# Graph layer with routed experts: sums of h in 256-column products, f16 gate, wide slot marks, an earlier w1 split and unread products in the routing tail

**Trace summary.** How to read it: one execution, slowest core, us unless ns; L and a number is a source line. 1 busy time by engine, 2 the same in 40 slices (tenths; PEclk the granted TensorE clock), 3 DMA queues, 4 the chain that set the end, 5 groups by cost and what they waited for, 6 DMA issues and landing times. The chain is left out here.

```text
span 1465.4 us, 38251 instructions
## 1 busy us (share of the span) xinstructions
PE 1331.1 (91%) x12056; PEld 907.9 (62%) x12058; DVE 1275.0 (87%) x2481; ACT 943.8 (64%) x2189; POOL 654.9 (45%) x654
## 2 busy tenths in 40 slices
PE   4798898967999999999999999999994799899985
PEld 3455555535566666666666666666662688889984
DVE  7999999997889999999999999999977487867774
ACT  4588787774666666666676666666663657465653
POOL 4557553062234333333433343433331577776575
PEclk8899999988999999999999999999997799999998
DMA  9211111000011111121111111111112343352320
GB/s 296 55 40 45 50 43 32 29 30 2 3 57 53 36 36 36 36 71 36 36 36 36 37 70 36 36 36 36 59 54 98 124 136 105 115 161 77 92 62 17
DMA packets 61415, 89.43 MB, mean 61 GB/s; under 512 B 10412, under 2 KB 40750, under 8 KB 61313
## 3 DMA queue, kind: packets, MB, share of 16 engines
q1 hardware_dynamic: 49999, 67.18, 13.9%
q0 software_dynamic: 11328, 21.23, 5.1%
HBM read 62.89 MB, written 35.01 MB: 67 GB/s over the span
## 5 line engine op out<-in xcount | busy, mean ns | idle before, releaser
L1521 PE MATMUL bank<-reg_b,reg_a 128*128 128x512 f16 x2401 | 636.5, 379 | 0.7 <-ACT reg_a L1139 0.7
L1139 ACT ACTIVATE reg_a<-bank 128x392 f16<-128x392 f32 x784 | 370.5, 497 | 214.2 <-PE bank L1515 212.8
L1734 DVE TENSOR_TENSOR reg_c<-iota_v,reg_c 128x2048 f16<-128x2048 f16 (+1 forms) x298 | 407.7, 1383 | 20.7 <-PE bank L1515 13.4
L1515 PEld LDWEIGHTS bank<-reg_a,reg_c 128*128 128x128 f16 x3136 | 213.8, 99 | 140.0 <-issue 6.6
L809 POOL COPY key_deg<-deg_k 128x1 f32 (+1 forms) x49 | 94.6, 1930 | 439.6 <-DVE reg_c L1871 439.6
L1521 PEld LDWEIGHTS bank<-reg_b,reg_a 128*128 128x128 f16 x2401 | 193.7, 97 | 117.1 <-issue 1.4
L1515 PE MATMUL bank<-reg_a,reg_c 128*128 128x98 f16 x3136 | 262.1, 208 | 4.4 <-issue 1.8
L1734 DVE TENSOR_TENSOR reg_a<-iota_h,reg_c 128x1568 f16<-128x1568 f16 x196 | 216.0, 1102 | 0.0
L1394 PE MATMUL bank<-reg_w,xnT_t 128*128 128x512 f16 x588 | 140.8, 391 | 6.5 <-DVE xnT_t L1805 5.7
L1691 PE MATMUL bank<-w_hi,hid_hi 128*128 128x256 f32 (+1 forms) x368 | 108.2, 294 | 11.5 <-DVE w_lo L2215 6.2
L1693 PE MATMUL bank<-w_hi,hid_lo 128*128 128x256 f32 (+1 forms) x368 | 105.5, 287 | 0.0
(11 more groups left out here) (344 smaller groups left out, 2548.8 us busy)
## 6 DMA issues: line engine op xcount, KB each, us to landing
reg_b<-in_L_ffn_w SPq DMA_DIRECT2D x16, 1024.0 KB, 5.0
tok_rows<-reg_e SPq DMA_DIRECT2D x24, 512.0 KB, 3.7
xnT_rows<-xnT_t SPq DMA_DIRECT2D x25, 256.0 KB, 2.0
x_t<-in_x SPq DMA_DIRECT2D x24, 256.0 KB
xnT_t<-xnT_rows SPq DMA_DIRECT2D x24, 256.0 KB, 2.9
out<-reg_e SPq DMA_DIRECT2D x24, 256.0 KB
reg_a<-in_x SPq DMA_DIRECT2D x1, 3072.0 KB, 25.4
reg_a<-in_x SPq DMA_DIRECT2D x1, 2560.0 KB, 14.3
```

Source lines behind the costliest of these rows:

```text
L1139: return a.activation(AT[k].rearrange("p h (w t) -> p h w t", w=2)[:, :, :, s * GROUP:(s + 1) * GROUP], tile_ps[bk][:, 0:GROUP * 2 * NB].r ...
L1515: ins = t_.matmul(tile_ps[bk][:, i * 2 * NB:(i + 1) * 2 * NB], lo_ring[c][:, s % CG * GROUP + i, :], hi_ring[c][:, s % CG * GROUP + i, :], ...
L1521: ins = t_.matmul(agg_ps[k][:, :], AT[k][:, h, :], h_all[:, h, :], start=(first and h == 0), stop=False)
L1734: return v_.tensor_tensor(out.rearrange("p t (v u) -> p t v u", u=2), iota.rearrange("p (v u) -> p v u", u=2).unsqueeze(1).to_broadcast(sh ...
```

**Old kernel.**

- median of 3 runs: 1465.63 us (1464.9 to 1466.82)
- the profiled execution's own time: 1466.71 us
- its span: 1465.4 us
- TensorE matmul busy: 1331.1 us (91%), 12,056 instructions
- VectorE busy: 1275.0 us (87%)
- ScalarE busy: 943.8 us (64%)
- GpSimd busy: 654.9 us (45%)
- 900 to 1080 us (aggregation): TensorE 180.00, VectorE 172.21, ScalarE 121.22 of 180 us, granted clock 1.00
- 1120 to 1140 us (tail): TensorE 3.30, VectorE 12.00, ScalarE 3.92 of 20 us, granted clock 0.50
- 1140 to 1160 us: TensorE 16.79 of 20 us, granted clock 0.71

**Computes.**

```
xn  = layernorm(x)                                  # x: 6250 x 256, f32
h   = xn * rsqrt(deg_out)                           # graph part
agg = segment_sum(h[src], dst) * rsqrt(deg_in)
g   = relu(agg @ W + b);  g = g / max(norm(g), 1e-12)
x   = x + g + mix(xn)                               # mix: 8 heads of k^T v, instance-normed k and v
xn2 = layernorm(x)
logits = xn2 @ gate_w + gate_b                      # 8 experts
idx, prb = argmax and its softmax probability
slot = running count of tokens per expert; kept while slot < 977
y   = (relu(xn2 @ w1[idx] + b1[idx]) @ w2[idx] + b2[idx]) * prb * kept
out = x + y
```

**Patch.**

- A sum of h is now two products of 256 columns with the same weights, both added up in the same 256 columns of PSUM. ScalarE alone evacuates it. The two-column product that closed each block's sum is left out where no extra rounds of edges can follow.
- The gate: `xn2` is split into f16 high and low parts (ScalarE and VectorE), transposed as f16, and multiplied with the gate's weights, which are normed and split beside those of the attention, in three f16 products for each half of the columns in place of one f32 product.
- The slot marks of a pair are set by four wide VectorE operations on integers; two casts and one comparison are gone.
- The load of the first expert's w1 is issued before the stores of the last pair, its high part is made in the tail and its low part next to the first rows.
- The first expert's row groups 2 and 3 are transposed and split between the first hidden units, and no longer ahead of them.
- TensorE has products that nobody reads at the places of the tail where it waits.

```diff
-        def sum_up(k, parts, first=False):
+        def sum_up(k, parts, first=False, last=False):
             for h in parts:
-                ins = t_.matmul(agg_ps[k][:, :], AT[k][:, h, :], h_all[:, h, :], start=(first and h == 0), stop=False)
+                for half in range(2):
+                    ins = t_.matmul(agg_ps[k][:, 0:D], AT[k][:, h, :], h_all[:, h, half * D:(half + 1) * D],
+                                    start=(first and h + half == 0), stop=(last and h == NB - 1 and half == 1))
...
-                    sum_up(1 - k, sum_part(s), True)
+                    ins = sum_up(1 - k, sum_part(s), True, not with_rounds)
+                    if s == SLOTS - 1 and not with_rounds:
+                        ins.then_inc(agg_done, 1)
                 fin(s)
-            if not fixed(b, 0):
-                more(b - 1, 1 - k, rounds_of(pe, b - 1) if with_rounds else None)
+            if not fixed(b, 0) and with_rounds:
+                more(b - 1, 1 - k, rounds_of(pe, b - 1))
...
-        def half_out(b, k):
-            act.wait_ge(agg_out, b + 1)
+        def agg_evac(b, k):
+            if not fixed(b, 0) and not fixed(b, 1) and not fixed(b, NB - 1):
+                act.wait_ge(fin_scaled, b - k)
             act.wait_ge(agg_done, b + 1)
             apart(act)
-            a.activation(agg_lo[:, k, :], agg_ps[k][:, D:2 * D], ACT.Copy, scale=rin[:, ds(b, 1)]).then_inc(agg_half, 1)
+            agg = last_fin.agg if fixed(b, NB - 1) else agg_s
+            a.activation(agg[:, k, :], agg_ps[k][:, 0:D], ACT.Copy, scale=rin[:, ds(b, 1)]).then_inc(agg_out, 1)
...
             if s == 10:
-                pe.wait_ge(fin_xn2, q + 1)
-                for m in range(w):
-                    ins = transpose2(o.tp_ps[:, m * D:(m + 1) * D], o.tok[:, m, :])
+                pe.wait_ge(fin_xn2_lo, q + 1)
+                for l in range(2):
+                    for m in range(w):
+                        for c in range(DC):
+                            at = slice(c * P, (c + 1) * P)
+                            ins = t_.transpose(o.tp_ps[:, l, m, at], o.xn2_hl[:, l, m, at], ident16[:, :])
...
-                    for c in range(DC):
-                        ins = t_.matmul(o.gate_ps[:, m, :], o.xn2T[:, m, c * P:(c + 1) * P], gate_w_sb[:, c, :],
-                                        start=(c == 0), stop=(c == DC - 1))
+                    ins = thirds(o.gate_ps[:, m, :], m, lambda l, c: mix_hl[:, l, c, D:DG], o.xn2T)
...
+            if s == 4:
+                act.wait_ge(fin_xn2, q + 1)
+                a.activation(o.xn2_hl[:, 0, 0:w, :], o.tok[:, 0:w, 0:D], ACT.Copy, scale=HSCALE).then_inc(fin_xn2_hi, 1)
...
+            if c == 1:
+                dve.wait_ge(fin_xn2_hi, q + 1)
+                v_.scalar_tensor_tensor(o.xn2_hl[:, 1, 0:w, :], o.tok[:, 0:w, 0:D], HSCALE, o.xn2_hl[:, 0, 0:w, :],
+                                        ALU.mult, ALU.subtract).then_inc(fin_xn2_lo, 1)
...
-            for m in range(w):
-                node = node_1[:, ds(p * 2 + m, 1)]
-                v_.tensor_scalar(o.low_hot[m], iota_128[:, :], low[:, m:m + 1], None, ALU.is_equal)
...
+            step(v_.tensor_tensor(high_hot, iota_64[:, :].unsqueeze(1).to_broadcast([P, w, n]), wide(high_i, n),
+                                  ALU.is_equal), q)
+            v_.tensor_tensor(o.low_hot[:, 0:w, :], iota_128[:, :].unsqueeze(1).to_broadcast([P, w, P]), wide(low_i, P),
+                             ALU.is_equal)
+            v_.tensor_tensor(o.high_val[:, 0:w, 0:n], high_hot, wide(node_1[:, ds(p * 2, w)], n), ALU.mult)
+            v_.tensor_tensor(o.high_val[:, 0:w, n:2 * n], high_hot, wide(prb, n), ALU.mult).then_inc(slot_hot, 1)
...
+        def busy(n):
+            for _ in range(n):
+                t_.matmul(bank[1][:, :], ones16[:, :], mix_hl[:, 0].rearrange("p c d -> p (c d)")[:, 0:512],
+                          start=True, stop=True)
...
             first(NQ, 6)
-            for s in (10, 13):
-                second(NQ - 1, s)
+            second(NQ - 1, 10)
+            busy(2)
+            second(NQ - 1, 13)
+            busy(6)
             first(NQ, 5)
-            for s in (10, 13):
-                second(NQ, s)
+            busy(12)
+            second(NQ, 10)
+            busy(2)
+            second(NQ, 13)
+            busy(10)
             first(NQ, 14)
+            busy(7)
             count(NQ)
+            busy(12)
             pe.wait_ge(inv_added, NQ + 1)
             place(NQ)
             t_.matmul(total_ps, ones16[:, :], routed[:, :], start=True, stop=True).then_inc(route_cum, 1)
+            busy(30)
...
-        rows_T(0, 0, range(XG2))
+        for p, n in ((0, 8), (1, 5)):
+            rows_T(0, 0, (p,))
+            busy(n)
...
+ROWS_LATE = {1: 2, 2: 3}
...
                     ins.then_inc(up_ready, 1)
+                    if fixed(e, 0) and g == 0 and f in ROWS_LATE:
+                        rows_T(0, 0, (ROWS_LATE[f],))
...
             second(NQ - 1, 15)
             second(NQ, 11)
+            high_w1(0)
             second(NQ, 15)
...
-        high_w1(0)
+        high_rows(0, (0,))
         high_w2(0)
-        high_rows(0, range(XG2))
+        high_rows(0, (1,))
```

More of the change, by code:

```diff
@@ L99 @@
 TINY = 1e-30
+DG = D + NE
 GROUPS = ((0, CT // 2), (CT // 2, CT // 4), (CT // 2 + CT // 4, CT - CT // 2 - CT // 4))
@@ L402, in build @@
     y_st = [sem(f"y_st{k}") for k in range(NY)]
-    Finish = namedtuple("Finish", "x xnT agg g relu mixed tok xn2T junk ss nr nc rn sd2 rstd bn mv log diff eq exp cum hot "
-                        "top first sum prb pos drop base place low high slot low_i high_i low_hot high_val "
+    Finish = namedtuple("Finish", "x xnT agg g relu mixed tok xn2_hl xn2T junk ss nr nc rn sd2 rstd bn mv log diff eq exp "
+                        "cum hot top first sum prb pos drop base place slot low_i high_i low_hot high_hot high_val "
                         "mix_ps tp_ps gate_ps cum_ps")
@@ L409, in build @@
     pair_fin = Finish(
[L410 to L413, removed]
+        x_t, xnT_t, agg_s, g_s, relu_h, mixed, tok_t, xn2_hl, xn2T, sq_junk, f_ss, f_nr, f_nc, f_rn, f_sd2, f_rstd, f_bn, f_mv,
+        r_log, r_diff, r_eq, r_exp, r_cum, r_hot, r_top, r_first, r_sum, r_prb, r_pos, r_drop, r_base, r_place,
+        r_slot, r_low_i, r_high_i, hots[:, 0:2 * P].rearrange("p (m v) -> p m v", m=2),
+        hots[:, 4 * P:5 * P].rearrange("p (m v) -> p m v", m=2), hots[:, 2 * P:4 * P].rearrange("p (m v) -> p m v", m=2),
+        mix_ps, tp_ps, gate_ps, cum_ps)
     places = iter(range(ATN, 2 * ATN))
@@ L423, in one, with halves @@
         return place_of(n).rearrange("p (m d) -> p m d", m=1)
+    def halves(part):
+        return part.bitcast(F16).rearrange("p (l m d) -> p l m d", l=2, m=1)
     last_fin = Finish(
-        one(D), place_of(D).bitcast(F16).rearrange("p (l m d) -> p l m d", l=2, m=1), one(D), one(D), one(D), one(D),
-        one(TOKW), one(D), [place_of(D)], *(place_of(1) for _ in range(6)), [place_of(6)], one(2),
+        one(D), halves(place_of(D)), one(D), one(D), one(D), one(D), one(TOKW), halves(reg_c[:, 0:D]),
+        halves(reg_c[:, D:2 * D]), [place_of(D)], *(place_of(1) for _ in range(6)), [place_of(6)], one(2),
         *(one(NE) for _ in range(5)), place_of(NE // 2).bitcast(F16).rearrange("p (m e) -> p m e", m=1),
-        *(place_of(1) for _ in range(10)), *(place_of(1).bitcast(I32) for _ in range(3)), [place_of(P)], [place_of(P)],
-        bank[2][:, 0:D].rearrange("p (m d) -> p m d", m=1), bank[5], bank[6][:, 0:NE].rearrange("p (m e) -> p m e", m=1),
+        *(place_of(1) for _ in range(8)), *(place_of(1).bitcast(I32) for _ in range(3)), one(P), one(NE * CT), one(P),
+        bank[2][:, 0:D].rearrange("p (m d) -> p m d", m=1),
+        halves(bank[5][:, 0:D]), bank[6][:, 0:NE].rearrange("p (m e) -> p m e", m=1),
         bank[3][:, 0:NE].rearrange("p (m e) -> p m e", m=1))
@@ L648, in _ @@
         load_w1(0)
+        finished(NQ - 1)
         load_w2(0)
@@ L1220, in second, with high_w1 @@
                 a.activation(o.exp[:, 0:w, :], o.diff[:, 0:w, :], ACT.Exp).then_inc(route_exp, 1)
+        def high_w1(e):
+            act.wait_ge(w1_in, (e + 1) * 16)
+            a.activation(w1_hi[:, :, :], w1_raw, ACT.Copy).then_inc(w1_hi_set, 1)
         def tail():
             last_rounds = rounds_of(act, NB - 1)
-            half_out(NB - 2, 1)
+            agg_evac(NB - 2, 1)
             for s in (8, 9, 11):
                 first(NQ - 1, s)
-            second(NQ - 1, 3)
+            for s in (3, 4):
+                second(NQ - 1, s)
             more(NB - 1, 0, last_rounds)
-            half_out(NB - 1, 0)
+            agg_evac(NB - 1, 0)
             second(NQ - 1, 11)
@@ L1232, in tail @@
                 first(NQ, s)
-            second(NQ, 3)
+            for s in (3, 4):
+                second(NQ, s)
             second(NQ - 1, 15)
             second(NQ, 11)
+            high_w1(0)
             second(NQ, 15)
         main_phase(act, gnn, prepare, first, second, tail)
```

(12 more changed lines are left out.)

80 lines of the change are left out of this document (39 added, 41 removed).

**After the run.** Faster: a run takes 1.1% less time than it did.

| | before | after |
|---|---|---|
| median | 1466.22 us (4 runs, 1464.9 to 1469.16) | 1451.40 us (4 runs, 1445.52 to 1453.43) |
| ratio | | 0.989, 95% interval 0.9857 to 0.9922 |
| span of the profiled execution | 1465.4 us | 1450.7 us |
| last closing product of the sums, from the start | 1110.51 us | 1097.31 us |
| first product of the first expert | 1147.01 us | 1131.68 us |

The kernel is 1.1% faster. The three landmarks split the gain of the profiled executions: 13.2 us by the end of the sums, 2.1 more by the first expert product, 1.1 more by that expert's second column group, and 1.7 given back behind it.

A forecast was written before the change was run, and what follows sets the result against it. The prediction took TensorE to bound the aggregation, with distances between matmul starts as terms: plus 8, minus 6, minus 11 make minus 9 us there, with minus 4 in the tail; likeliest 1452 us, range 1439 to 1463.

The forecast's parts named there:

- minus 9 in the aggregation: Aggregation, about 430 to 1110 us: sums lose 8 us, closing product gives 6, f16 gate 11; together minus 9.
- 256-column sums lose 8 us: Aggregation, TensorE: two 256-column products cost 0.2167 us for one 512-column product's 0.2133; 2,401 sums lose about 8 us.
- The closing product gives 6 us: Aggregation, TensorE: the two-column closing product goes in nearly all 49 blocks, taken at 0.12 us each; minus 6 us.
- The f16 gate gives 11 us: Aggregation, TensorE: f32 gate's 0.81 us per pair becomes 0.36 in f16; minus 0.45, times 24, minus 11 us.
- VectorE stays under TensorE: Aggregation: VectorE loses two evacuations per pair and gains one split, so it stays under TensorE; no size given.
- The tail gives 4 us: Routing tail: about 3 us off gathered-row waits, about 3 from the held clock, 1 to 2 returned; minus 4 us.
- the 1 to 2 that the forecast gave back: Routing tail: added split steps, and unread products ahead of ready work, return 1 to 2 us.
- The late row groups: Routing tail: expert products start after two of four row groups; with w1's split moved, about 3 us off.
- The earlier w1 split: Routing tail: w1's split out of the gathers' way; with products starting after two row groups, about 3 us off.
- Unread products were forecast at 3 us: Routing tail: unread products hold up the granted clock, 0.50 from 1120 to 1140 us before; worth about 3 us.
- The way it could have ended slower: Aggregation: 256-column products start 0.116 us apart; sums lose 45 us against 21 gained, about 1490 us; slower, chance 0.07.

**Why the prediction was right, and which of its terms were not.**

**The time.** Forecast: 1452 us, of which minus 9 in the aggregation and minus 4 in the tail. Measured: 1451.40. In the profiles the aggregation gave 13.2 us and the tail 3.2 (to the first expert's second column group); 1.7 were given back later. The main cause is the aggregation: TensorE's products of a pair of blocks got cheaper, and a pair takes 30.49 us for 31.05, over some 22 steady pairs. The mechanism was right in the main; that the sum came within 1 us is in part luck, since the aggregation gave 4 us more than forecast and the tail and what follows it 2 to 3 less.

**How the aggregation adds up.** The blocks alternate between a longer and a shorter one, as parts of the finish fall into the one or the other. Their lengths in us, from the distances between products that TensorE makes once per block:

| kernel | longer block | shorter block |
|---|---|---|
| before | 15.84 | 15.21 |
| before, with the sums in halves | 15.97 | 15.33 |
| changed, with the closing product back | 15.97 | 14.83 |
| changed, with the f32 gate back | 15.75 | 15.12 |
| changed, its first two steady pairs | 15.75 | 14.62 |
| changed, later pairs | 15.76 | 14.73 |

The halves add 0.13 to either block. The closing product's absence takes 0.21 off either, the f16 gate 0.50 off the shorter one. That is 0.25 - 0.42 - 0.50 = minus 0.67 us per pair, and the changed kernel's first two steady pairs are as short as that. Then its shorter block settles 0.11 us higher, and minus 0.56 is left, as measured. The 0.11 is put down to VectorE: the shorter block is the one that grew by 0.58 when VectorE got one more operation per pair. The wide slot marks and the adding up in the same columns were not tried alone; in this sum nothing is left for them on TensorE.

**256-column sums lose 8 us.** Right in sign, a little large: with the sums in halves as the only change the kernel took 1472.02 us for 1466.04, a loss of 6.0, or 0.25 us per pair. The forecast read 0.2133 us for a 512-column product from three of them; over the aggregation they start 0.215 us apart.

**The closing product gives 6 us.** Right in number, by luck: with it put back into the changed kernel the time was 1458.12 us, 6.7 more. It had been summed at 0.12 us each; it costs 0.21 in either block, about 10 us for 49 of them, but the shorter block of the changed kernel hides 0.11 of its 0.21.

**The f16 gate gives 11 us.** Its products on TensorE did shrink by 0.50 us per pair, for 0.45 summed. With the f32 gate put back the pair grew by only 0.38 us and the kernel by 6.3. Two things took the rest. The 0.11 us of the shorter block is one: VectorE, which waits 0.8 us per pair for TensorE with the f32 gate, waits for no other engine with the f16 one, so part of TensorE's saving has no taker. And the split of xn2 lies on the tail's chain: at full clock, the stretch from the pair's routing products to the last block's placing products takes 8.7 us with the f16 gate and 7.6 with the f32 one.

**"VectorE stays under TensorE."** This premise was the weak one. Before, VectorE was already busy 172 of 180 us. In the changed kernel one unread 128x512 addition per pair on VectorE lengthened the pair by 0.58 us, nearly all that VectorE got (0.60): there is no room. The change took two evacuations per pair off VectorE, but its busy time, over ten pairs, fell only from 29.61 to 29.03 us per pair, as it got the split of xn2 and one more of its marks per pair fell beside an operation of GpSimd and took twice its time (three for two). With 512-column sums back and VectorE adding the halves again, TensorE had less to do, yet the pair took 31.24 us and the kernel 1464.33. The prediction booked the halves as a loss of 8 us; in this kernel they are what makes the rest possible, worth 13 us beside the f16 gate, since they take an evacuation per block off VectorE. The way to TensorE runs through ScalarE: it waits in order for xn2 from VectorE (2.57 us in that run), tiles pile up in PSUM, and TensorE stood 0.90 us.

**The tail gives 4 us.** About right in sum. The slot list came 1.4 us later after the last closing product than before (23.1 for 21.8), within the 1 to 2 that the forecast gave back. The late row groups are worth 2.3 us: with all four ahead again the expert's second column group came that much later. The earlier w1 split is worth 1.2 at the first expert product, since a gather issue took 2.40 us beside the low part and 1.00 otherwise; the medians do not show it (0.3). Unread products were forecast at 3 us. Without them the clock was 0.50 in the tail and the expert's second column group 2.3 us later from the slot list, but the median was the same, 1451.35 us. Part of it they gave back in the profiled execution: ten of them at granted clock 0.50 held the products that place the tokens up by 1.2 us. With other numbers of them the kernel took 1447.59 us; that the numbers did this is not shown, since with the old numbers, too, the clock stayed up at this place in the profiles of five kernels out of eight.

**The way it could have ended slower** was that thousands of 256-column products start 0.116 us apart. They started 0.108 to 0.109 apart.

**What to carry to other kernels.**

Where two engines are both over 90% busy, a change that costs the one that seems to set the pace can still win by what it takes off the other: put each part back alone, and add an unread operation to the second engine to see whether it has room. A part that is put back alone shows less than its price where another engine holds the kernel (0.31 us here for 0.42); block by block, and at the start of the loop, where the other engine is not yet late, the full price can be read. An engine that works in order hands another's lateness on, so a new step that waits belongs where its input is long there. Unread products that hold the clock can delay real work when they run on past the wait that they fill (1.2 us here), and one profile does not tell how often the clock falls: look at several.

**What the runs showed of the hardware.**

VectorE's marks take about twice as long beside GpSimd's operations on 128x512 f32 tensors when those have begun first. Timeline of the changed kernel, VectorE and then GpSimd:

```profile
903.86 2.04 DVE L1780 TENSOR_TENSOR reg_a<-iota_h,reg_c 128x1568 f16<-128x1568 f16 x1
905.82 2.29 DVE L1780 TENSOR_TENSOR reg_c<-iota_v,reg_c 128x2048 f16<-128x2048 f16 x1
908.04 0.96 DVE L1780 TENSOR_TENSOR reg_a<-iota_h,reg_c 128x1568 f16<-128x1568 f16 x1
```

```profile
903.42 1.65 POOL L869 TENSOR_TENSOR reg_e<-reg_e,norm_bc 128x512 f32<-128x512 f32 x1 [0.57 <-ACT reg_e L1160]
905.25 1.78 POOL L873 TENSOR_TENSOR reg_e<-reg_e,gnn_b_bc 128x512 f32<-128x512 f32 x1 [0.18 <-POOL reg_e L869]
```

The same 1568-element marks took 2.04 us beside GpSimd and 0.96 after it. A mark that began first was not slowed: in the kernel before, 2048-element marks that began 0.26 us ahead of GpSimd's operation kept 1.21 us, and that operation took 2.08 us, for 1.64 in the changed kernel where it began first. The Trainium skill, "SBUF — State Buffer", section "Who interferes with whom", says that a VectorE instruction with two SBUF inputs contends with a GpSimd instruction that reads SBUF; these rows agree. The same section holds that a VectorE operation on two tensors does not stall the issue of gathers; here, in the traces of all fourteen kernels, the gather that was issued while VectorE made the low part of w1 (2.28 to 2.29 us) took 2.19 to 2.61 us, and the ones next to it 0.99 to 1.13; the measurement decides, and here it speaks against the Trainium skill.

A pair of weight load and 256-column product started every 0.108 to 0.109 us, thousands of them, and 8-column f16 products every 0.025, each with 128 columns of weights.
